# A four-layer graph network on one core: edges in chunks of 127 rows instead of 128

## The chip, the core and the metric

One core of a Trainium2 chip runs the whole kernel. The metric is the device time of one execution in microseconds (us); lower is better. Engines are TensorE (PE), VectorE (DVE), ScalarE (ACT), GpSimd (POOL) and SyncE (SP); SP and ACT also issue DMAs, and POOL issues the indirect ones.

## What is computed

Four layers over a graph of 12,500 nodes (48 features each) and 412,500 directed edges sorted by destination, some 33 per node. Each layer normalizes the rows, takes a relu, and adds a sum over incoming edges:

```python
h = relu(layernorm(x)); x = x + relu(segment_sum(w[e] * (h @ W)[src]) + b)
h = relu(layernorm(x)); x = x + segment_sum(w[e] * h[src])
h = relu(layernorm(x)); x = x + S(S(h)),  S(y) = segment_sum(w[e] * y[src])
h = relu(layernorm(x)); x = x + (1 + eps) * h + segment_sum(relu(h[src] + edge_attr[e]))
```

So there are four weighted sums over the edges and a fifth with edge features (`edge_attr`, 412,500 x 48 floats).

## The kernel before

**Chunks.** The edge list is cut into supers of `SUPER = 8 * 128 = 1024` edges: 128 partitions of 8 consecutive edges. A super is a slot `r` of a ring of four, and four supers are a round. 412,500 edges make `ROUNDS` = 101 rounds, `S` = 404 supers, of which `FULL` = 402 are full; the rest is 852 edges, `REST_P` = 106 partitions of 8 and `REST_J` = 4 edges. `prepare` loads sources, destinations and weights, turns them on PE and keeps them as tables `edge_ends` and `edge_w` of one column per super.

**One super.** ACT copies the super's indices and weights out of the tables (`stage_edges`, L554 to L558). POOL gathers 8 times 128 rows of `h` (192 bytes each) from HBM by index (`gather`, L573). DVE makes 8 selection matrices of 128 x 64 (`select_destinations`, L584): which of 64 nodes of a window each edge goes to, times its weight. PE multiplies rows and selections into a bank (`multiply`, L600), DVE adds the 48 x 64 result to `acc` (`add_window`, L613). POOL gathers the next super into a slot once its indices are staged and PE has multiplied the slot's last super; ACT stages it once its last rows have landed and its selections are made (`stage_next`, L564).

```python
            pool.wait_ge(idx_staged, i * RING + (r + 1))
            pool.wait_ge(multiplied, i * RING + (r + 1))
            for j in range(CHUNKS):
                pool.indirect_dma_start(rows[:, r, j, :], None, h_dram[:, :], ...
                ).then_inc(gathered[r], 16)
```

**Five sums.** The first 256 supers (`FIRST_ROUND` = 64 rounds) go another way in the four weighted sums: as dense matrices. The first sum, `building_sum`, makes them in 36 blocks (`BLOCKS`), from slots that POOL gathers for each block (L915, 112 partitions of 64 elements), stores them in HBM and multiplies them with `h`; beside it, the remaining `GATHER_ROUNDS` = 37 rounds are gathered as above, round u beside block u and the last one behind the blocks. The next three sums, `dense_sum`, load each block (14 pieces of 784 KB, L725) and multiply it (L736), and PE takes the four supers of one round in between; DVE adds the block at L747. The last of the 37 rounds comes behind the blocks. The fifth sum, `edge_sum` with features, gathers all 101 rounds; SP loads each super's 128 x 384 features into a ring of four slots as soon as PE has multiplied the slot's last super (L680), DVE adds them to the rows (L667), ACT takes the relu (L638). POOL fills the feature slots past the last edge behind its last gather (`memset`, L631), and SP loads the rest of 106 partitions and of one partition behind that (L691, L693). Between sums, `update` turns `acc`, normalizes, and stores `h` to HBM (L517).

Of the kernel before, what the change touches and what calls it, by code (L numbers as in the profile page):

```python
# [5 lines left out]
def gnn_kernel(nc, x, src, dst, edge_attr, edge_weight, weight, bias, eps, out):  # L6
# [23 lines left out]
    N, D = x.shape  # L30
# [3 lines left out]
    SUPER = CHUNKS * P  # L34
# [53 lines left out]
    with ctx:  # L88
        def sb(name, shape, dt=fp32):
            return ctx.enter_context(nc.sbuf_tensor(name, shape, dt))  # L90


        edge_w = sb("edge_w", [P, S, CHUNKS])
        edge_ends = sb("edge_ends", [P, S, 2, CHUNKS], int16)
# [20 lines left out]
        iota_now = sb("iota_now", [P, WINDOW])  # L115
# [6 lines left out]
        features = arena[:, 0:RING * CHUNKS * D].rearrange("p (r j d) -> p r j d", r=RING, j=CHUNKS)  # L122
# [16 lines left out]
        def prepare():  # L139
# [18 lines left out]
            turned = [banks[i][:, 0:HALF * P].rearrange("p (j s) -> p j s", j=HALF) for i in range(2)]  # L158
# [238 lines left out]
        def update(kind, first=False):  # L397
# [7 lines left out]
            with nc.Block() as block:  # L405
# [17 lines left out]
                if kind != "last":  # L423
                    @block.gpsimd
                    def _(pool):

                        pool.tensor_copy(iota_now[:, :], iota[:, 0:WINDOW])
# [106 lines left out]
        src_idx = sb("src_idx", [P, RING, CHUNKS], int32)  # L534
        dst_w = sb("dst_w", [P, RING, 2, CHUNKS])
        rows = sb("rows", [P, RING, CHUNKS, D])
        SELECTS = 2
        select = sb("select", [P, SELECTS, CHUNKS, WINDOW])
# [77 lines left out]
        def edge_sum(with_features=False):  # L616
# [3 lines left out]
            with nc.Fori(0, (widest >> WINDOW_BITS) + 1):  # L620
                with nc.Block() as block:
# [50 lines left out]
                    if with_features:  # L672
                        @block.sync
                        def _(sp):
                            wide = edge_attr[0:FULL * SUPER, :].rearrange("(s p j) d -> s p j d", p=P, j=CHUNKS)
# [6 lines left out]
                            for r in range(RING):  # L682
# [6 lines left out]
                                if r == FULL % RING:  # L689
                                    e0, e1 = FULL * SUPER, FULL * SUPER + REST_P * CHUNKS  # L690
                                    sp.dma_start(slot[0:REST_P, :, :], edge_attr[e0:e1, :]  # L691
                                                 .rearrange("(p j) d -> p j d", j=CHUNKS)).then_inc(part_loaded, 16)
                                    sp.dma_start(slot[REST_P:REST_P + 1, 0:REST_J, :], edge_attr[e1:E, :]  # L693
                                                 .rearrange("(p j) d -> p j d", p=1)).then_inc(part_loaded, 16)
                                    sp.wait_ge(part_loaded, 32)
# [383 lines left out]
        def building_sum():  # L1079
# [3 lines left out]
            with nc.Block() as block:  # L1083
# [30 lines left out]
                def _(act):  # L1114
# [14 lines left out]
                    evict_tile(act, BLOCKS - 1, last=True)  # L1129

# [72 lines left out]
```

## Time and profile before

| | before |
|---|---|
| median of 3 runs | 11910.51 us (11908.45 to 11914.3) |
| the profiled execution | 11930.12 us, span 11928.3 us |
| busy share of the span | PE 68%, PE weight load 54%, DVE 36%, ACT 19%, POOL 66% |
| mean granted PE clock | 0.802 |
| moved by DMA | 1929.36 MB, mean 162 GB/s |

The profile is of one execution; its own time stands 19.6 us (0.16%) above the median of the runs that were not profiled. Its sums lie one after the other: `building_sum` from about 150 to 3070 us, three times `dense_sum` to 4643, 6181 and 7698 us, and the sum with features from 7743 to 11905 us. An average over the span says little here: the first four sums keep PE at nine tenths and more, and the last one at under two tenths. So each stage is read for itself. POOL's busy time is that of its instructions alone; the 0.3 us that it needs between two of them are not in it.

### The profile page before, as it was taken

Reading aid. Unit: us, or ns where it says so; the run is one execution under the profiler, and the core shown is the slowest. Engines: PE = TensorE matmul, PEld = TensorE weight load, DVE = VectorE, ACT = ScalarE, POOL = GpSimd, SP = SyncE. Lnnn points to the kernel's source line nnn. Section 1 sums busy time; section 2 is a strip of 40 time slices with the busy share of each in tenths; the row PEclk is TensorE's granted clock in tenths of the full one; section 3 lists DMA queues with packets and bytes.
Section 4 is the critical chain, followed back from the end, with each engine's and each line's share of the span. In section 5 each row is a group of like instructions: output and inputs, shape, how many; then the busy total and the mean of one; then the engine's idle time right before and its main releaser. Section 6 shows DMA issues by size and latency. Waiting matters only on the chain. (4 is left out here: it accounts for less than half of the span.)

```text
span 11928.3 us, 232309 instructions
## 1 busy us (share of the span) xinstructions
PE 8100.5 (68%) x82262; PEld 6460.8 (54%) x82262; DVE 4309.3 (36%) x18178; ACT 2219.8 (19%) x5620; POOL 7860.5 (66%) x8150
## 2 busy tenths in 40 slices
PE   5999999999899998999989999811111111111112
PEld 4999999999666665666666666511111111111111
DVE  7777777777422222222222222222222222222222
ACT  3555555555100000000000000000000000000000
POOL 3444444444477776777777777677777777777776
PEclk8999999999899998999999999855555555555555
DMA  2444444444599997999989999711111111111111
GB/s 99 155 156 156 155 156 154 150 153 155 187 296 297 297 295 232 296 297 295 296 253 296 296 296 296 217 38 38 38 38 38 38 38 38 38 38 38 39 39 39
DMA packets 1141811, 1929.36 MB, mean 162 GB/s; under 512 B 164004, under 2 KB 1119859, under 8 KB 1121068
## 3 DMA queue, kind: packets, MB, share of 16 engines
q1 hardware_dynamic: 880501, 1717.33, 42.7%
q0 software_dynamic: 259872, 200.52, 8.3%
q8 instruction: 446, 7.31, 0.2%
q10 hardware_dynamic: 790, 2.55, 0.1%
q14 instruction: 202, 1.65, 0.0%
HBM read 1500.59 MB, written 419.16 MB: 161 GB/s over the span
## 5 line engine op out<-in xcount | busy, mean ns | idle before, releaser
L573 POOL DMA_INDIRECT rows<-h_rows,src_idx x7968 | 7652.8, 960 | 3175.0 <-issue 2387.6
L736 PE MATMUL bank<-arena,h_sb 128*48 128x224 f32 x21168 | 4081.9, 353 | 87.7 <-DMA arena<-dense 87.7
L600 PE MATMUL bank<-select,rows 128*48 128x64 f32 x15936 | 1407.4, 258 | 3463.3 <-DVE acc L613 2374.8
L736 PEld LDWEIGHTS bank<-arena,h_sb 128*48 128x48 f32 x21168 | 2577.7, 123 | 1435.5 <-DMA arena<-dense 88.2
L600 PEld LDWEIGHTS bank<-select,rows 128*48 128x48 f32 x15936 | 1302.4, 155 | 3598.5 <-issue 3520.5
L1005 ACT ACTIVATE arena<-bank 128x392 f32<-128x392 f32 x2016 | 1636.0, 931 | 1208.7 <-PE bank L991 1204.6
L584 DVE TENSOR_SCALAR select<-iota_now,dst_w 128x64 f32<-128x64 f32 x7968 | 1727.4, 313 | 120.4 <-issue 79.4
L1015 PE MATMUL bank<-arena,h_sb 128*48 128x56 f32 x28224 | 1592.2, 216 | 0.5 <-DVE acc L1027 0.4
L1015 PEld LDWEIGHTS bank<-arena,h_sb 128*48 128x48 f32 x28224 | 1475.4, 125 | 87.6 <-issue 6.4
L976 DVE TENSOR_SCALAR arena<-iota,arena 128x128 f32<-128x128 f32 x4032 | 1422.6, 354 | 116.4 <-issue 110.8
L613 DVE TENSOR_TENSOR acc<-acc,bank 48x64 f32 x996 | 212.7, 214 | 3304.5 <-PE bank L600 2915.5
L667 DVE TENSOR_TENSOR rows<-rows,arena 128x384 f32<-128x384 f32 x404 | 228.3, 565 | 2800.2 <-DMA rows<-h_rows,src_idx 2775.3
L991 PE MATMUL bank<-arena 64*128 64x98 f32 x16128 | 1166.9, 290 | 105.8 <-issue 102.5
L978 DVE TENSOR_SCALAR arena<-iota,arena 128x98 f32<-128x98 f32 x4032 | 1132.9, 281 | 0.0
L991 PEld LDWEIGHTS bank<-arena 64*128 64x128 f32 x16128 | 1021.4, 196 | 166.5 <-issue 110.6
L554 ACT ACTIVATE src_idx<-edge_ends 128x8 int32 (+1 forms) x996 | 203.1, 204 | 4294.5 <-DVE select L584 2388.7
L638 ACT ACTIVATE rows<-rows 128x384 f32<-128x384 f32 x404 | 211.0, 522 | 3828.3 <-DVE rows L667 3828.3
L915 POOL DMA_INDIRECT arena<-src,arena x72 | 67.8, 942 | 582.6 <-ACT arena L924 571.3
L747 DVE TENSOR_TENSOR acc<-acc,bank 48x224 f32 x108 | 40.9, 379 | 1039.4 <-PE bank L736 1039.4
L558 ACT ACTIVATE dst_w<-edge_w 128x8 f32 (+1 forms) x996 | 196.1, 197 | 0.0
L556 ACT ACTIVATE dst_w<-edge_ends 128x8 f32 (+1 forms) x996 | 195.3, 196 | 0.2 <-issue 0.2
L431 POOL MEMSET acc<- 48x12608 f32 x4 | 42.4, 10598 | 85.6 <-PE bank L417 47.2
(113 smaller groups left out, 760.7 us busy)
## 6 DMA issues: line engine op xcount, KB each, us to landing
arena<-dense SPq DMA_DIRECT2D x1512, 784.0 KB
dense<-arena SPq DMA_DIRECT2D x144, 2744.0 KB
rows<-h_rows,src_idx POOLq DMA_INDIRECT x7968
arena<-edge_attr SPq DMA_DIRECT2D x402, 192.0 KB, 2.4
h_rows<-h_sb SPq DMA_DIRECT2D x10, 1176.0 KB
x_sb<-x ACTq DMA_DIRECT2D x1, 2058.0 KB
out<-x_sb SPq DMA_DIRECT2D x2, 1029.0 KB
arena<-dst SPq DMA_DIRECT2D x3, 512.0 KB
```

What stands on the lines that cost most here:

```text
L573: pool.indirect_dma_start(rows[:, r, j, :], None, h_dram[:, :], bass.IndirectOffsetOnAxis(ap=src_idx[:, r, j:j + 1], axis=0),).then_inc(ga ...
L584: last = dve.tensor_scalar(select[:, r % SELECTS, j, :], iota_now[:, :], dst_w[:, r, 0, j:j + 1], dst_w[:, r, 1, j:j + 1] if weighted else ...
L600: last = pe.matmul(bank[0:D, 0:WINDOW], rows[:, r, j, :], select[:, r % SELECTS, j, :], start=(j == 0), stop=(j == CHUNKS - 1))
L613: dve.tensor_tensor(window, window, banks[r % 2 if two_banks else r][0:D, 0:WINDOW], ALU.add).then_inc(added, 1)
L638: act.activation(rows[:, r, :, :], rows[:, r, :, :], ACT.Relu)\
L667: dve.tensor_tensor(rows[:, r, :, :], rows[:, r, :, :], features[:, r, :, :], ALU.add).then_inc(summed, 1)
L736: last = pe.matmul(banks[4][0:D, 0:WIDE], h_sb[:, b * LOW + l, :], piece[:, l, :, :], start=(b == 0 and l == 0), stop=(b == PIECES - 1 and ...
L976: dve.tensor_scalar(hot_low[:, q % HOTS, m, :], iota[:, 0:P], tables[:, 0, j:j + 1], tables[:, 2, j:j + 1], ALU.is_equal, ALU.mult)
L978: last = dve.tensor_scalar(hot_high[:, q % HOTS, m, :], iota[:, 0:T], tables[:, 1, j:j + 1], None, ALU.is_equal, ALU.bypass)
L991: last = pe.matmul(HALF_BANKS[half][q % HOT_BANKS][:, T * m:T * (m + 1)], hot_low[of_half, q % HOTS, m, :], hot_high[of_half, q % HOTS, m, :],
L1005: act.activation(regions[:, k % 2, :, half, of_pairs].rearrange("p t m -> p m t"), HALF_BANKS[half][q % HOT_BANKS][:, 0:T * BANK_PAIRS] .r ...
L1015: last = pe.matmul(banks[4][0:D, 0:SUB], h_sb[:, t, :], regions[:, k % 2, t, :, :].rearrange("p h i -> p (h i)"), start=(t == 0), stop=(t ...
```

## The change

The partition count of a chunk becomes a constant of its own, `EDGE_ROWS = 127`, and all tables and buffers of the edges get 127 partitions. A super is then 1016 edges: 102 rounds, 408 supers, 406 of them full, and a rest of 4 edges (`REST_P` = 0, `REST_J` = 4). 256 supers still go the dense way, in the same 36 blocks of 128 partitions, so `GATHER_ROUNDS` becomes 38.

```diff
-    SUPER = CHUNKS * P
+    EDGE_ROWS = 127
+    SUPER = CHUNKS * EDGE_ROWS
...
-        edge_w = sb("edge_w", [P, S, CHUNKS])
-        edge_ends = sb("edge_ends", [P, S, 2, CHUNKS], int16)
+        edge_w = sb("edge_w", [EDGE_ROWS, S, CHUNKS])
+        edge_ends = sb("edge_ends", [EDGE_ROWS, S, 2, CHUNKS], int16)
...
-        src_idx = sb("src_idx", [P, RING, CHUNKS], int32)
-        dst_w = sb("dst_w", [P, RING, 2, CHUNKS])
-        rows = sb("rows", [P, RING, CHUNKS, D])
+        src_idx = sb("src_idx", [EDGE_ROWS, RING, CHUNKS], int32)
+        dst_w = sb("dst_w", [EDGE_ROWS, RING, 2, CHUNKS])
+        rows = sb("rows", [EDGE_ROWS, RING, CHUNKS, D])
...
-                            wide = edge_attr[0:FULL * SUPER, :].rearrange("(s p j) d -> s p j d", p=P, j=CHUNKS)
+                            wide = edge_attr[0:FULL * SUPER, :].rearrange("(s p j) d -> s p j d", p=EDGE_ROWS, j=CHUNKS)
...
-                                    sp.wait_ge(part_loaded, 32)
+                                    if REST_P:
...
+                                    if REST_J:
...
+                                    sp.wait_ge(part_loaded, 16 * ((REST_P > 0) + (REST_J > 0)))
...
                     evict_tile(act, BLOCKS - 1, last=True)
+                    with act.Fori(BLOCKS, GATHER_ROUNDS - 1) as i:
+                        for r in range(RING):
+                            stage_next(act, i, r, FIRST)
```

The same change of `P` to `EDGE_ROWS` is made for `select`, `iota_now`, the feature slots and the banks in which the tables are turned. Line numbers below the first lines move by one to six.

POOL, in the loop of the sum with features and behind it, before (`rows` takes the gathered rows, the memset fills unused feature slots):

```order
L573 DMA rows<-h_rows,src_idx 128x48 x8
L569 REGISTER_ALU
L573 DMA rows<-h_rows,src_idx 128x48 x8
L569 REGISTER_ALU
L573 DMA rows<-h_rows,src_idx 128x48 x8
L624 REGISTER_ALU
L624 COMPARE_AND_BRANCH
L631 MEMSET arena 128x384 x2
```

and now:

```order
L574 DMA rows<-h_rows,src_idx 127x48 x8
L570 REGISTER_ALU
L574 DMA rows<-h_rows,src_idx 127x48 x8
L570 REGISTER_ALU
L574 DMA rows<-h_rows,src_idx 127x48 x8
L625 REGISTER_ALU
L625 COMPARE_AND_BRANCH
L632 MEMSET arena 127x384 x2
```

The instructions of a round are the same in number and order; the row count of each gather is 127, and the loop runs once more.

SP, the feature loads of the last round of the loop and what follows, before:

```order
L680 DMA arena<-edge_attr 128x384
L677 REGISTER_ALU
L677 COMPARE_AND_BRANCH
L686 DMA arena<-edge_attr 128x384 x2
L691 DMA arena<-edge_attr 106x384
L693 DMA arena<-edge_attr 1x192
```

and now:

```order
L681 DMA arena<-edge_attr 127x384
L678 REGISTER_ALU
L678 COMPARE_AND_BRANCH
L687 DMA arena<-edge_attr 127x384 x2
L696 DMA arena<-edge_attr 1x192
```

The loads have 127 partitions, and the load of 106 partitions is gone.

ACT, the end of the last block of `building_sum`, where `stage_next` copies indices and weights for a coming super, before:

```order
L554 ACTIVATE src_idx<-edge_ends 128x8
L556 ACTIVATE dst_w<-edge_ends 128x8
L558 ACTIVATE dst_w<-edge_w 128x8
L554 ACTIVATE src_idx<-edge_ends 128x8
L556 ACTIVATE dst_w<-edge_ends 128x8
L558 ACTIVATE dst_w<-edge_w 128x8
L1083 UNCONDITIONAL_BRANCH
```

The branch of L1083 ends the sum's program. Now the end of that program reads:

```order
L555 ACTIVATE src_idx<-edge_ends 127x8
L557 ACTIVATE dst_w<-edge_ends 127x8
L559 ACTIVATE dst_w<-edge_w 127x8
L1133 REGISTER_ALU
L1133 COMPARE_AND_BRANCH
L1086 UNCONDITIONAL_BRANCH
```

A loop of one pass (L1133) stages four more supers, those of the round that is added behind the blocks.

## Rows read from the trace of the kernel before

**Rows 1.** The page: span; busy time of the engines; PE, POOL and clock in 40 slices.

```profile
span 11928.3 us, 232309 instructions
PE 8100.5 (68%) x82262; PEld 6460.8 (54%) x82262; DVE 4309.3 (36%) x18178; ACT 2219.8 (19%) x5620; POOL 7860.5 (66%) x8150
...
PE   5999999999899998999989999811111111111112
...
POOL 3444444444477776777777777677777777777776
PEclk8999999999899998999999999855555555555555
```

**Rows 2.** The gathers alone (L573): durations in ns, and idle time of POOL before them.

```profile
L573 POOL DMA_INDIRECT rows<-h_rows,src_idx x7968: 941/945/1468, 165.2 to 11888.6; - x200
...
  issue: 2387.6, 7833
  ACT src_idx L554: 785.3, 128
```

**Rows 3.** Timeline, first dense_sum: first and last gather, last block, last multiply and addition.

```profile
3151.51 0.97 POOL L573 DMA_INDIRECT rows<-h_rows,src_idx  x1 [20.85 <-ACT src_idx L554]
...
4621.23 0.38 DVE L747 TENSOR_TENSOR acc<-acc,bank 48x224 f32 x1 [9.66 <-PE bank L736]
...
4631.60 0.95 POOL L573 DMA_INDIRECT rows<-h_rows,src_idx  x1 [0.30 <-issue]
...
4637.57 1.91 PE L600 MATMUL bank<-select,rows 128*48 128x64 f32 x16 [6.35 <-DMA rows<-h_rows,src_idx]
4640.25 0.21 DVE L613 TENSOR_TENSOR acc<-acc,bank 48x64 f32 x1 [8.05 <-PE bank L600]
```

**Rows 4.** Timeline: additions of the last two blocks of the second dense_sum.

```profile
6118.56 0.38 DVE L747 TENSOR_TENSOR acc<-acc,bank 48x224 f32 x1 [9.65 <-PE bank L736]
...
6159.21 0.38 DVE L747 TENSOR_TENSOR acc<-acc,bank 48x224 f32 x1 [9.65 <-PE bank L736]
```

**Rows 5.** Timeline, end of building_sum: last block added, last gather, last multiply.

```profile
3051.12 0.20 DVE L1027 TENSOR_TENSOR acc<-acc,bank 48x56 f32<-48x56 f32 x1 [2.44 <-PE bank L1015]
...
3059.22 0.94 POOL L573 DMA_INDIRECT rows<-h_rows,src_idx  x1 [0.30 <-issue]
...
3065.44 1.91 PE L600 MATMUL bank<-select,rows 128*48 128x64 f32 x16 [6.65 <-DMA rows<-h_rows,src_idx]
```

**Rows 6.** Timeline, sum with features: first and last gather, rest's load, its addition.

```profile
7743.87 0.97 POOL L573 DMA_INDIRECT rows<-h_rows,src_idx  x1 [20.84 <-ACT src_idx L554]
...
11888.58 0.94 POOL L573 DMA_INDIRECT rows<-h_rows,src_idx  x1 [0.30 <-issue]
...
11889.98 0.31 SPq L691 DMA_DIRECT2D arena<-edge_attr  x1
...
11898.17 0.56 DVE L667 TENSOR_TENSOR rows<-rows,arena 128x384 f32<-128x384 f32 x1 [24.87 <-SPq L696]
```

**Rows 7.** The slot gathers of 112 partitions (L915): count, durations in ns.

```profile
L915 POOL DMA_INDIRECT arena<-src,arena x72: 921/930/977, 151.3 to 2853.9; - x72
L915 POOL DMA_INDIRECT arena<-edge_weight,arena x72: 923/964/989, 152.6 to 2855.2; - x72
```

**Rows 8.** DMA queues from 9000 to 11800 us: packets, MB, share of 16 engines.

```profile
DMA packets 109200, 107.51 MB, mean 38 GB/s; under 512 B 39312, under 2 KB 109200, under 8 KB 109200
q0 software_dynamic: 69888, 53.81, 11.3%
q1 hardware_dynamic: 39312, 53.69, 6.5%
arena<-edge_attr SPq DMA_DIRECT2D x273, 192.0 KB, 2.4
rows<-h_rows,src_idx POOLq DMA_INDIRECT x2184
```

**Rows 9.** DMA queues from 11889.9 to 11899 us, around the load of 106 partitions.

```profile
q1 hardware_dynamic: 110, 0.16, 4.8%
```

More of the change, by code:

```diff
@@ L113, in gnn_kernel @@
         acc = sb("acc", [D, ACC])
-        iota_now = sb("iota_now", [P, WINDOW])
+        iota_now = sb("iota_now", [EDGE_ROWS, WINDOW])
         base_now = sb("base_now", [1, S], int32)
@@ L121, in gnn_kernel @@
         pieces = arena[:, 0:SLOTS * PIECE].rearrange("p (b k f) -> p b k f", b=SLOTS, k=SUBS)
-        features = arena[:, 0:RING * CHUNKS * D].rearrange("p (r j d) -> p r j d", r=RING, j=CHUNKS)
+        features = arena[0:EDGE_ROWS, 0:RING * CHUNKS * D].rearrange("p (r j d) -> p r j d", r=RING, j=CHUNKS)
         def sem(name):
@@ L157, in prepare @@
             assert cut[0] <= ARENA
-            turned = [banks[i][:, 0:HALF * P].rearrange("p (j s) -> p j s", j=HALF) for i in range(2)]
+            turned = [banks[i][0:EDGE_ROWS, 0:HALF * P].rearrange("p (j s) -> p j s", j=HALF) for i in range(2)]
             turned_ends = banks[2][:, 0:3 * P].rearrange("p (i s) -> p i s", i=3)
@@ L425, in _ @@
                     def _(pool):
-                        pool.tensor_copy(iota_now[:, :], iota[:, 0:WINDOW])
+                        pool.tensor_copy(iota_now[:, :], iota[0:EDGE_ROWS, 0:WINDOW])
                         pool.tensor_copy(base_now[:, :], base_row[:, :])
@@ L531, in _ @@
                         pool.sem_clear(signal)
-        src_idx = sb("src_idx", [P, RING, CHUNKS], int32)
-        dst_w = sb("dst_w", [P, RING, 2, CHUNKS])
-        rows = sb("rows", [P, RING, CHUNKS, D])
+        src_idx = sb("src_idx", [EDGE_ROWS, RING, CHUNKS], int32)
+        dst_w = sb("dst_w", [EDGE_ROWS, RING, 2, CHUNKS])
+        rows = sb("rows", [EDGE_ROWS, RING, CHUNKS, D])
         SELECTS = 2
-        select = sb("select", [P, SELECTS, CHUNKS, WINDOW])
+        select = sb("select", [EDGE_ROWS, SELECTS, CHUNKS, WINDOW])
         idx_staged, dst_staged = sem("idx_staged"), sem("dst_staged")
@@ L690, in _ @@
                                     e0, e1 = FULL * SUPER, FULL * SUPER + REST_P * CHUNKS
[L691 to L694, printed above, removed]
-                                    sp.wait_ge(part_loaded, 32)
+                                    if REST_P:
+                                        sp.dma_start(slot[0:REST_P, :, :], edge_attr[e0:e1, :]
+                                                     .rearrange("(p j) d -> p j d", j=CHUNKS)).then_inc(part_loaded, 16)
+                                    if REST_J:
+                                        sp.dma_start(slot[REST_P:REST_P + 1, 0:REST_J, :], edge_attr[e1:E, :]
+                                                     .rearrange("(p j) d -> p j d", p=1)).then_inc(part_loaded, 16)
+                                    sp.wait_ge(part_loaded, 16 * ((REST_P > 0) + (REST_J > 0)))
                                 sp.sem_inc(features_loaded[r], 16)
```

## Prediction

> **What bounds the kernel now.** The page comes first [rows 1]. In slices 2 to 26 PE is busy eight or nine tenths, in the last fourteen one tenth, at the lower clock, while POOL stands at seven tenths. The chain of waits names no line with more than 0% here, so the bound is read stage by stage, in the timeline, from POOL's gathers.
>
> The view of the gathers alone tells why seven tenths is full [rows 2]. A gather is busy for 945 ns (median), and in nearly all cases (7833 of 7968) the idle time before it is "issue", 2387.6 us in all, 0.305 us each: it waited for nothing. The period of a gather is 1.25 us. Only 128 gathers waited, for ACT's indices, 785.3 us in all.
>
> In the first `dense_sum` the first gather starts at 3151.51 and the last ends at 4632.55 [rows 3]: 1481.0 us for 37 rounds of 32, or 1.2508 us each. POOL never stops, and the sum's last multiply waits 6.35 us for the last rows, to start 5.0 us after that gather's end. POOL sets the end. PE is close behind: blocks are added 40.65 us apart [rows 4], against 32 x 1.2508 = 40.0 us for POOL's round, but PE has 36 blocks (1463 us) and POOL 37 rounds.
>
> In the sum with features POOL works from 7743.87 to 11889.52 [rows 6], 4145.7 us for 3232 gathers: 1.283 us each, 10.26 a super, 41.05 a round. POOL bounds this third of the kernel alone.
>
> In `building_sum` PE bounds until its last block is added at 3051.1, and the last round follows: last gather at 3059.22, last multiply at 3065.44, which waited for its rows [rows 5].
>
> **The change, part by part.**
>
> *More gathers.* Before, the four weighted sums have 37 rounds and the last 101: (4 x 37 + 101) x 32 = 7968 gathers. Now (4 x 38 + 102) x 32 = 8128, that is 160 more. The sums see them so:
> - each `dense_sum`: POOL already sets its end, so one round adds its whole 32 x 1.2508 = 40.0 us; three times: +120.0;
> - `building_sum`: the added round can be staged only behind the round that ends the sum now, since a slot's next gather needs that slot's multiply. Nothing covers it: +40.0;
> - the sum with features: +41.0.
>
> Together **+201.0 us**. Nothing is taken off against it: the rows gathered even grow, from 7968 x 128 = 1,019,904 to 8128 x 127 = 1,032,256, as 256 supers of 1016 edges leave 2048 more edges to the gathers.
>
> *The price of one gather on POOL.* No row shows a gather of 127 rows. The nearest are those of 112 rows [rows 7]: 930 and 964 ns by their medians, against 945 for 128. Sixteen rows less moved the price by -15 to +19 ns, so a price per row can't be seen, and one row less gives nothing. But both counts divide by 16, and 127 does not. How the rows are dealt out is in the packets [rows 8]: 69,888 packets over 2184 gathers are 32 each. Of the window's 39,312 small ones, 16 x 2184 are the gathers' and 16 x 273 those of the feature loads (39,312 in all, exactly). So a gather is 16 packets of 8 rows and 16 small ones that signal. With 127 rows the sharing must be another, and the price is open to both sides. Lower: if most of the 945 ns is spent per engine served (the same at 7 and at 8 rows each), fewer engines cost less; the floor is the bare 0.3 us between instructions. Higher: if what counts is how many rows one engine gets, the step from 7 to 8 is at most 945 - 930 = 15 ns, and 127 on one engine would be 119 x 15 = 1785 ns more. I take the price as it is, 945 ns, because the nearest rows on both sides of 127 lie within 20 ns of it, and keep both ends as rivals.
>
> *Later landings.* The gathers' share is 11.3% of 16 engines over 2800 us, 2.32 us of engine time each [rows 8], now spread over sixteen. On one engine it would take up to 2.2 us longer to land. In the loops that is covered: a super's rows are wanted three supers (some 30 us) before POOL needs the slot again, and landing takes 5.0 us [rows 3]. Five sums end on a landing: 5 x 2 = **+10 us**. If the rows are spread as now, it is nothing.
>
> *The feature loads.* The 273 full loads of the window have 39,312 packets, 144 each: 128 rows and 16 signals [rows 8]. The load of 106 partitions, with that of one partition beside it, has 110 [rows 9]: 106 + 1 rows leave 3 signals, two and one. So 106 = 2 x 53 was carried by two engines, and 127 has no divisor but 1. Each load of 127 partitions then goes through one engine. By the Trainium skill ("DMA: Bandwidth & Descriptors", on why a DMA increments its semaphore by 16) the number of engines is the largest divisor, up to 16, of the slowest dimension, 127 partitions giving one; the trace agrees with its three signals. The time of a row: 6.5% x 16 x 2800 / 273 = 10.67 us of engine time a load, 83 ns a row, when sixteen engines work at once; 4.8% x 16 x 9.1 us / 107 = 65 ns when two do. So 127 rows on one engine take 8.3 to 10.6 us. That engine also carries its part of the gathers, 8 x 2.32 / 16 = 1.16 us a super. Sum 9.4 to 11.7 us a super, against POOL's 10.26. I take 65 ns, the row with few engines at work: 9.4 us, hidden with 0.8 us to spare, since the loads run up to four supers ahead. If that cover is gone, the sum with features goes at the engine's pace (rival A).
>
> *The end.* Before, the load of 106 partitions stood behind POOL's fill: 11898.17 - 11889.52 = 8.65 us from the last gather to the addition [rows 6]. Now 4 edges are loaded, and the landing of the last gather, 5.0 us, comes last: **-3 us**. ACT's four added stagings run beside POOL; PE, DVE and ACT have the same instructions on 127 partitions, and their time doesn't go by partitions. These are nothing.
>
> **Sum:** 11930.1 (the profiled execution) + 201.0 + 10 - 3 = 12138. The median stands 19.6 us under the profiled time, so 12,118, and I say **12,120 us**, 1.8% slower.
>
> **Rivals.**
>
> *A. The features' engine becomes the bound.* At 83 ns a row, 408 supers x 11.75 us = 4794 us replace 4146: +648, and the four other sums' +160: 11930 + 808 - 20 = 12,720. For it: the price of the many full loads. Against: that price is from sixteen engines pulling at once. The rule named above is what brings it about, here as the mechanism of loads queued on one engine; it decides as soon as a row costs over 72 ns ((10.26 - 1.16) / 127).
>
> *B. A gather becomes cheaper on POOL: faster.* Fewer engines to serve per gather. It decides, against no change, from a price 0.03 us lower. Then the next bounds come up: in the sum with features the one engine at 9.4 us, 408 x 9.4 = 3835, -311 us. In the weighted sums the added round stays behind the blocks. At a period of 1.0 us it takes 2 + 32 + 8 = 42 us behind the last block (first multiply, gathers, landing with product and addition), where 19 follow it now (4621.2 to 4640.3 [rows 3]): +23 three times. In `building_sum` 14 us lie between the last block and the last multiply [rows 5], and it would be 42: +28. Sum -214: 11930 - 214 - 20 = 11,700. With one engine alone at 63 ns a row it is 11,600. For it: 7 or 8 rows an engine cost the same, so the price isn't in the rows. Against: a gather makes 16 signals now, and if all sixteen engines still signal, nothing is saved. The same page has it so for DMAs of GpSimd: all sixteen engines post their increment whatever the shape; no row here shows it for an odd count.
>
> *C. A gather becomes dearer on POOL.* Rows for one engine are written one after the other, 15 ns each. POOL's period rises at once to every sum it bounds: each 0.1 us costs (3 x 1216 + 3264) x 0.1 = 691 us. At +0.25 us it is 12,120 + 1728 = 13,850. At the upper end, +1.785, the period is 3.04: +2216 in each `dense_sum`, +5884 with features (3264 x 3.07 against 4146), +980 in `building_sum` (1216 x 3.04 + 144 slot gathers x 1.25 = 3877, against 2895 from the first gather [rows 2] to the last [rows 5]): about 25,400 us. For it: the 15 ns between 112 and 128 rows. Against: the other pair of 112 rows is 19 ns dearer than 128, so the step may be nothing.
>
> *D. The rows are still dealt over sixteen engines, eight to each and seven to the last.* Then the layout does nothing to the gathers and only the added rounds count: 12,110, inside the forecast.
>
> **How the numbers follow.** The forecast with D has 0.31, A 0.11, B 0.29 (of it 0.03 within 0.2%, and 0.03 below 11,590), C up to +0.25 us 0.12, C beyond it 0.17. A measurement of this kernel can tell 0.2%, 24 us, from no change. Faster is 0.26, same 0.03, slower 0.31 + 0.11 + 0.12 + 0.17 = 0.71. Cases of both signs lie in the range; the forecast's own, with the landings and the extra rounds as they may fall, is 12,090 to 12,160. The range from 11,590 to 13,850 leaves out the far end of C and a little of B, 0.20.
>
> **What would show it.** Right: gathers at 940 to 950 ns median with 0.30 us before them, 8128 of them; three `dense_sum` stages each 40 us longer; features in 128 packets a load (127 rows, one signal), 9 to 10 us from issue to landing, and DVE's wait at the feature addition still put down to the gathered rows. Rival A shows as that wait put down to SP's loads. B and C show in the median of the gather alone, D in 32 packets per gather still. The forecast is wrong if the gather's median leaves 945 by more than 30 ns to either side, or if DVE waits for features.

## The result, and the profile after

After the change the kernel takes **28579.42 us** (median of 3 runs, 28574.35 to 28581.66), against 11910.51: a ratio of 2.399 (95%: 2.394 to 2.405). The forecast of 12,120 and its range are far off; the upper end of rival C, about 25,400, is the nearest figure in the prediction.

The page of the kernel after, to be read against [rows 1]:

```profile
span 28579.8 us, 233811 instructions
PE 9687.5 (34%) x82582; PEld 7535.1 (26%) x82582; DVE 6669.6 (23%) x18362; ACT 2242.7 (8%) x5684; POOL 20981.5 (73%) x8310
...
PE   6777774444443444443444443000000000000000
...
POOL 5666666777776777777777777777777777777777
PEclk7888886777776777776777776555555555555555
```

POOL's line is as full as before, but PE's now shows gaps in the dense sums as well: POOL bounds every stage. What one gather costs is in the view of its line, beside [rows 2]:

```profile
L574 POOL DMA_INDIRECT rows<-h_rows,src_idx x8128: 2533/2541/3151, 169.0 to 28544.1; - x199
...
  issue: 7201.1, 8124
  ACT src_idx L555: 66.0, 4
```

There are 8128 gathers, as forecast, but each takes 2541 ns where it took 945. The idle time before them is still "issue", yet three times the 2387.6 us of before: 8124 times the usual 0.305 are 2478 us, and 4723 us are new. The timeline of POOL in the sum with features shows where they lie; the last column is the idle time before each gather:

```profile
24997.77 2.54 POOL L574 DMA_INDIRECT rows<-h_rows,src_idx  x1 [0.30 <-issue]
25000.62 2.55 POOL L574 DMA_INDIRECT rows<-h_rows,src_idx  x1 [0.30 <-issue]
25006.66 2.54 POOL L574 DMA_INDIRECT rows<-h_rows,src_idx  x1 [3.50 <-issue]
25009.50 2.54 POOL L574 DMA_INDIRECT rows<-h_rows,src_idx  x1 [0.30 <-issue]
25012.35 2.86 POOL L574 DMA_INDIRECT rows<-h_rows,src_idx  x1 [0.30 <-issue]
25015.52 2.54 POOL L574 DMA_INDIRECT rows<-h_rows,src_idx  x1 [0.31 <-issue]
...
25032.95 2.54 POOL L574 DMA_INDIRECT rows<-h_rows,src_idx  x1 [3.50 <-issue]
```

Once in eight gathers, 26.29 us apart, POOL stands still for 3.50 us, though it waits for no signal of the program. What it waits for is worked out behind the run pause127. In the dense sums, where the DMA engines also carry the blocks, the same gap is longer:

```profile
15000.57 2.55 POOL L574 DMA_INDIRECT rows<-h_rows,src_idx  x1 [0.30 <-issue]
15009.98 2.54 POOL L574 DMA_INDIRECT rows<-h_rows,src_idx  x1 [6.87 <-issue]
```

The DMA queues from 22000 to 26000 us, beside [rows 8], tell how the rows are dealt out:

```profile
q0 software_dynamic: 136869, 39.19, 32.1%
q1 hardware_dynamic: 19584, 29.85, 2.3%
...
rows<-h_rows,src_idx POOLq DMA_INDIRECT x1222, 5.8
```

136,869 packets over 1222 gathers are 112 each instead of 32, and 39.19 MB over 1222 are 32,070 bytes instead of 24,640. The records of the single packets resolve it. The first column is the start in us from the span's start, then queue, duration in ns and bytes; these are the large ones of one gather:

```
24989.675  q0  439  4224
24990.111  q0  164  4224
24990.271  q0  171  4224
24990.435  q0  214  4224
24990.643  q0  214  4224
24990.852  q0  167  3264
```

5 x 4224 + 3264 = 24,384 bytes are all 127 rows of 192, one packet after the other: one engine. Beside them lie 90 packets of 88 or 68 bytes, six for each of the 15 other engines, 5 x 88 + 68 = 508 = 127 x 4 bytes: 127 entries of four bytes for an engine that gets no row. With 16 signals that makes 6 + 90 + 16 = 112 packets and 24,384 + 15 x 508 + 64 = 32,068 bytes. Sixteen times 127 entries are written for a gather, where 16 x 8 were before.

The features came out nearly as forecast. 19,584 packets over 153 loads are 128 each, 127 rows and one signal on one engine. A row takes 65 ns in the median and 76 in the mean, a load 9.6 us, and the loads are hidden: DVE's addition waited for gathered rows 406 times, and for features only at the very end.

```profile
L668 DVE TENSOR_TENSOR rows<-rows,arena x408: 551/558/632, 17886.2 to 28552.1; 127x384 f32<-127x384 f32 x136
...
  DMA rows<-h_rows,src_idx: 8807.0, 406
  SPq L699: 48.4, 1
```

**Where the time went.** POOL's gathers and the idle time before them are 20775.7 + 7267.1 = 28042.8 us of the span; before they were 7652.8 + 3175.0 = 10827.8 of 11928.3. Busy time grew by 13,123 us: 160 more gathers at 0.95 are 152, and 8128 x 1.596 (2541 - 945 ns) are 12,972. "Issue" grew by 4814 us, 4723 of it in the stalls, and the waits for ACT's indices fell from 785 to 66. All else on POOL shrank by 564 us, nearly all of it the wait of the slot gathers for ACT (571 us before, 11 now): `building_sum` is now bound by POOL too, and the next sum's first copy on POOL starts at 4880 us instead of 3072. The three dense sums take 4337, 4307 and 4283 us, where they took 1517 to 1571, and the last sum, from 17,808 us, takes 10,772 instead of 4230.

### The profile page after: what moved, and what is told of

It reads as the page before. It is cut to its first block and busy times, and to the rows that moved or that the text cites. A ratio compares the mean times of both kernels' runs of the same rounds, so it can differ in the third digit from the quotient of the medians.

```text
span 28579.8 us, 233811 instructions
## 1 busy us (share of the span) xinstructions
PE 9687.5 (34%) x82582; PEld 7535.1 (26%) x82582; DVE 6669.6 (23%) x18362; ACT 2242.7 (8%) x5684; POOL 20981.5 (73%) x8310
## 3 DMA queue, kind: packets, MB, share of 16 engines
q10 hardware_dynamic: 790, 2.55, 0.0%
## 5 line engine op out<-in xcount | busy, mean ns | idle before, releaser
L574 POOL DMA_INDIRECT rows<-h_rows,src_idx x8128 | 20775.7, 2556 | 7267.1 <-issue 7201.1
L601 PE MATMUL bank<-select,rows 127*48 127x64 f32 x16256 | 1929.3, 312 | 18223.8 <-DMA rows<-h_rows,src_idx 8266.6
L601 PEld LDWEIGHTS bank<-select,rows 127*48 127x48 f32 x16256 | 1737.9, 198 | 18491.5 <-issue 16425.0
L739 PE MATMUL bank<-arena,h_sb 128*48 128x224 f32 x21168 | 4693.0, 388 | 87.6 <-DMA arena<-dense 87.6
L739 PEld LDWEIGHTS bank<-arena,h_sb 128*48 128x48 f32 x21168 | 2875.1, 138 | 1771.0 <-issue 541.2
L585 DVE TENSOR_SCALAR select<-iota_now,dst_w 127x64 f32<-127x64 f32 x8128 | 2941.0, 770 | 115.7 <-issue 82.2
L979 DVE TENSOR_SCALAR arena<-iota,arena 128x128 f32<-128x128 f32 x4032 | 2517.6, 627 | 65.1 <-issue 59.5
L668 DVE TENSOR_TENSOR rows<-rows,arena 127x384 f32<-127x384 f32 x408 | 229.6, 563 | 8855.4 <-DMA rows<-h_rows,src_idx 8807.0
L981 DVE TENSOR_SCALAR arena<-iota,arena 128x98 f32<-128x98 f32 x4032 | 2232.3, 554 | 0.0
L1018 PEld LDWEIGHTS bank<-arena,h_sb 128*48 128x48 f32 x28224 | 1644.7, 136 | 104.1 <-issue 40.1
L639 ACT ACTIVATE rows<-rows 127x384 f32<-127x384 f32 x408 | 213.1, 522 | 10366.9 <-DVE rows L668 10366.9
```

Source lines behind the costliest of these rows:

```text
L585: last = dve.tensor_scalar(select[:, r % SELECTS, j, :], iota_now[:, :], dst_w[:, r, 0, j:j + 1], dst_w[:, r, 1, j:j + 1] if weighted else ...
L601: last = pe.matmul(bank[0:D, 0:WINDOW], rows[:, r, j, :], select[:, r % SELECTS, j, :], start=(j == 0), stop=(j == CHUNKS - 1))
L639: act.activation(rows[:, r, :, :], rows[:, r, :, :], ACT.Relu)\
L668: dve.tensor_tensor(rows[:, r, :, :], rows[:, r, :, :], features[:, r, :, :], ALU.add).then_inc(summed, 1)
L739: last = pe.matmul(banks[4][0:D, 0:WIDE], h_sb[:, b * LOW + l, :], piece[:, l, :, :], start=(b == 0 and l == 0), stop=(b == PIECES - 1 and ...
L979: dve.tensor_scalar(hot_low[:, q % HOTS, m, :], iota[:, 0:P], tables[:, 0, j:j + 1], tables[:, 2, j:j + 1], ALU.is_equal, ALU.mult)
```

## Experiments

Expectations stand as they were written before each run. Kernels with a ratio were timed in turn with the kernel before; the others are one profiled run. "Idle" is POOL's idle time before a gather.

### wide_gather: the new layout, gathers of 128 rows

The tables, selections and sums keep 127 partitions; only the gather moves 128 rows, the last by an index that is always 0.

```diff
+                    pool.memset(src_idx[:, :, :], 0)
...
-        src_idx = sb("src_idx", [EDGE_ROWS, RING, CHUNKS], int32)
+        src_idx = sb("src_idx", [P, RING, CHUNKS], int32)
...
-        rows = sb("rows", [EDGE_ROWS, RING, CHUNKS, D])
+        rows = sb("rows", [P, RING, CHUNKS, D])
...
```

> The changed layout (127 rows a chunk, 408 supers, feature loads of 127 partitions), but each gather moves 128 rows, the last of them row 0 of h, which nothing reads. Theory 1 (depth: POOL pays some 13.4 ns for each row that the fullest DMA engine gets, and 127 rows go to one engine): the gather's median is back at 945 ns, DVE's selections are back near 313 ns from 770, POOL's stall every eight gathers is gone, and the time is 12,090 to 12,160 us, the added rounds alone, if the feature loads on one engine stay hidden. Rival A of the prediction (the features' engine bounds the last sum): 12,600 to 12,800 us, and DVE's feature addition waits for SP's loads. Theory 3 (the cost comes from the 127-partition tables and the layout, not from the gathers' row count): still near 28,500 us.

12054.39 us, ratio 1.0128 (1.0111 to 1.0145).

```profile
L575 POOL DMA_INDIRECT rows<-h_rows,src_idx x8128: 941/944/1473, 169.1 to 12015.6; - x199
...
  issue: 2425.6, 7955
```

The same 8128 gathers, with the features in loads of 127 partitions, cost 154 us more than the kernel before, 1.3% (the time is 36 us under the least that was expected of this run); the whole rest hangs on the one row that is missing from each gather. By stage, in the profiled executions, `building_sum` ends 48 us later and the three dense sums take 132 us more together, near the forecast's 40 each. The last sum is 55 us shorter though it has a round more; late_add (below) bears on that.

### rows126: another count that sixteen doesn't divide

Against the kernel after:

```diff
-    EDGE_ROWS = 127
+    EDGE_ROWS = 126
```

> Chunks and gathers of 126 rows (412 supers, 8288 gathers). 126 = 14 x 9. Theory 1 (depth, the number of engines being the largest divisor up to 16): 14 engines of 9 rows, gather 945 + 13 = 958 ns, no regular stall, time 11,910 + 320 x 1.25 + 8288 x 0.013 = about 12,400 us. Theory 2 (every row count that isn't a multiple of 16 takes a slow way that costs by the row): 2.5 us a gather and 28,000 to 29,500 us.

12620.96 us, ratio 1.0603 (1.0586 to 1.0621), gathers of 989 ns (median) and no stall. So it isn't every odd share that is slow: 126 = 14 x 9 costs 44 ns, not 1600. The forecasts of 958 ns and 12,400 us were too low. A gather has 14 packets of 1728 bytes (9 rows) and two of 36 bytes: 14 engines carry rows, and the other two get nine entries of four bytes.

### sweep_a: eight widths in one super

In the layout before, the eight gathers of a super move 128, 126, 124, 122, 120, 119, 113 and 64 rows.

```diff
-            for j in range(CHUNKS):
-                pool.indirect_dma_start(
-                    rows[:, r, j, :], None, h_dram[:, :],
-                    bass.IndirectOffsetOnAxis(ap=src_idx[:, r, j:j + 1], axis=0),
+            pool.indirect_dma_start(rows[0:128, r, 0, :], None, h_dram[:, :], bass.IndirectOffsetOnAxis(ap=src_idx[0:128, r, 0:1], axis=0)).then_inc(gathered[r], 16)
+            pool.indirect_dma_start(rows[0:126, r, 1, :], None, h_dram[:, :], bass.IndirectOffsetOnAxis(ap=src_idx[0:126, r, 1:2], axis=0)).then_inc(gathered[r], 16)
...
```

The rows left out are not fetched; `rows` is set to zero once at the kernel's start, here and in the runs below that leave rows out.

> The kernel before with its eight gathers of a super at 128, 126, 124, 122, 120, 119, 113 and 64 rows, each on a line of its own; the rows left out are not fetched, so that part of the sums is missing. Theory 1, 838 ns + 13.4 ns a row of depth, with the largest divisor up to 16 as the number of engines (16, 14, 4, 2, 15, 7, 1, 16, so 8, 9, 31, 61, 8, 17, 113, 4 rows deep): medians of 945, 959, 1253, 1655, 945, 1066, 2352 and 892 ns. Theory 2 (slow by the row off multiples of 16): 945, then 2526, 2500, 2473, 2446, 2433, 2352, and 945 or less for 64. Gathers that share POOL's program do not change each other's price in either.

The lines of 128, 126, 124, 122, 120, 119, 113 and 64 rows, in this order:

```profile
L573 POOL DMA_INDIRECT rows<-h_rows,src_idx x996: 950/960/1470, 166.6 to 14119.0; - x200
...
L574 POOL DMA_INDIRECT rows<-h_rows,src_idx x996: 999/1006/1163, 167.9 to 14120.3; - x200
...
L575 POOL DMA_INDIRECT rows<-h_rows,src_idx x996: 1281/1293/1481, 169.3 to 14121.6; - x200
...
L576 POOL DMA_INDIRECT rows<-h_rows,src_idx x996: 1675/1687/1702, 170.9 to 14123.2; - x200
...
L577 POOL DMA_INDIRECT rows<-h_rows,src_idx x996: 990/997/1196, 172.9 to 14125.2; - x200
...
L578 POOL DMA_INDIRECT rows<-h_rows,src_idx x996: 1104/1111/1309, 174.2 to 14126.5; - x200
...
L579 POOL DMA_INDIRECT rows<-h_rows,src_idx x996: 2363/2370/2630, 175.6 to 14127.9; - x200
...
L580 POOL DMA_INDIRECT rows<-h_rows,src_idx x996: 912/919/933, 178.3 to 14130.6; - x200
```

The order isn't that of the rows: 113 cost 2370 ns, 120 cost 997. Divide each count by its largest divisor up to 16: 120 = 15 x 8, 126 = 14 x 9, 119 = 7 x 17, 124 = 4 x 31, 122 = 2 x 61 and 113 = 1 x 113. From 997 ns at 8 rows an engine the price then rises to 1006 at 9, 1111 at 17, 1293 at 31, 1687 at 61 and 2370 at 113: (2370 - 997) / 105 = 13.1 ns a row, and each of the points lies within 5 ns of that line. 127 would be 997 + 119 x 13.1 = 2556, and 2541 is what it takes in the kernel after. Sixteen engines are cheaper at the same depth, 960 against 997. Each width stands at one place of the super here, but the place isn't what counts: in kernels of their own (below) 113 rows take 2353 ns at all eight places and 122 rows 1658, in the median.

### cut127: the layout before, gathers cut to 127 rows

The sweep's edit with 127 in all eight; the edge of row 128 of each gather is left out of the sums.

> The kernel before (128 rows a chunk, 404 supers, feature loads of 128 partitions), but each gather moves only its first 127 rows; the 128th is not fetched, so one edge in 128 is missing in the gathered sums. It is the converse of the run with 128-row gathers in the new layout. Theory 1 (depth): all of the change's loss is in the gathers, median 2541 ns, stall of 3.2 us before a super's eighth gather, and about 28,580 - 160 x 3.25 = 28,060 us. Theory 3 (layout): 11,900 us.

28052.78 us. Lines L573 to L580 are the gathers one to eight of a super:

```profile
L578 POOL DMA_INDIRECT rows<-h_rows,src_idx x996 | 2552.2, 2562 | 303.9 <-issue 303.9
...
L580 POOL DMA_INDIRECT rows<-h_rows,src_idx x996 | 2529.8, 2540 | 4964.4 <-issue 4964.4
```

With the row count of the gather alone changed, nearly the whole loss is there. Here each gather has a line of its own, and the stall stands before the eighth alone: 4964.4 / 996 = 4.98 us against 0.30 before the others.

### cut113, deep7, deep6, cut122, mixed: when does POOL stall?

The same edit with 113 rows in all eight; with 128 in the first and 127 in seven; with 128 in two and 127 in six; with 122 in all. `mixed` is the layout of wide_gather with 127 rows in the first four gathers and 128 in the others.

> As before with each gather cut to 113 rows, also a prime (rows 113 to 127 are not fetched). Price by depth: 838 + 13.4 x 113 = 2352 ns. The stall tells two theories apart. Ring of descriptors (1024 to an engine, filled by gathers of rows + 1): 114 a gather, eight gathers are 912, so the stall moves to the ninth gather, that is through the super, about once in 9 gathers. Bound to the super (something that resets with the super's semaphore): still before the eighth of each super. Bound to speed (only back-to-back gathers over some length stall): the same as for 127 or none.

> The kernel before with the first gather of each super at 128 rows and the other seven at 127 (row 127 of those is not fetched). 9 + 7 x 128 = 905 descriptors of an engine a super. Ring theory: the stall comes after some 1024 descriptors, a gather later in each super than in the last, about once in 8.9 gathers. Super theory: before the eighth gather of each super. In the run with four deep and four flat gathers no gap was over 0.9 us, which speaks against a plain ring; if the stall needs eight deep ones in one super, there is none here. Time: 7968 x 1.25 replaced by 6972 x 2.845 + 996 x 1.25, stages bound by POOL, 24,500 to 26,500 us.

> The kernel before with the first two gathers of each super at 128 rows and six at 127 (row 127 of those is not fetched). Stalls so far: once in eight gathers with 8 deep of 127, 8 deep of 113, and 7 deep + 1 flat; none with 4 + 4. Store theory (descriptors of an engine are counted up to about a thousand, and when the count is reached POOL waits for all that is under way): 6 x 128 + 2 x 9 = 786 a super, so a stall once in 10 to 11 gathers. Rate theory (only so many deep gathers in a row outrun the DMA engines; two flat ones in between give it back): no gap over 1 us. Time: 24,000 less 996 x 1.6, 22,300 to 22,900 us with little or no stall.

> The kernel before with each gather cut to 122 rows (the others are not fetched). 122 = 2 x 61: two engines, 61 rows deep. Price by the run with eight widths: 1687 ns. Store theory: 62 x 8 = 496 a super, a stall of about 3 us once in 16 gathers. Rate theory: a gather every 1.99 us puts 31 descriptors a microsecond on each engine, against 45 in the change and 33 in the run with four deep of eight, which had no stall: none here. Time 11,900 + 0.743 x (3 x 1184 + 3232) = 16,900 us.

> The changed layout with the first four gathers of each super at 127 rows and the last four at 128. The gathers: 2541 and 945 ns in both theories of the price. The stall: in the change POOL stands 3.2 us longer once in eight gathers. If that is a store of descriptors of fixed size that fills (127 + 1 slots of each engine a gather, eight of them 1024), four gathers of 128 and four of 9 take 548 slots a super, and the stall comes once in 1.87 supers, so after 14 or 16 gathers in turn, drifting through the super. If it belongs to the super (its waits and semaphores), it stays at once in eight gathers, always before the same gather. Time by the first: about 12,120 + 4064 x 1.6 = 18,600 us plus some 540 stalls of 3 us, 20,000 to 21,000 less what PE's bound stages hide.

| kernel | us | gathers, mean ns | mean idle (issue) at its longest, us | where |
|---|---|---|---|---|
| cut127 | 28052.78 | 2556 | 4.98 | before the 8th |
| cut113 | 25087.91 | 2358 | 3.58 | before the 1st |
| deep7 | 24237.39 | 967; 2546 | 2.80 | before the 2nd |
| deep6 | 21002.02 | 968; 2548 | 0.99 | before the 4th |
| cut122 | 16877.38 | 1671 | 0.49 | before the 1st, in `building_sum` alone |
| mixed | 18015.81 | 954; 2550 | 0.3 | no gap over 0.9 but waits for ACT's indices |

Elsewhere each has the usual 0.30. `mixed` was expected at 20,000 to 21,000 and came out at 18,016, and deep6 at 22,300 to 22,900 and came out at 21,002: with four or six deep gathers in eight the stall is gone or small. In deep6 it shows in the first four sums alone, before 467 gathers; in the last sum no gap is over 0.31. The 0.49 of cut122 is 40 gaps in `building_sum`, one a block, and behind that sum it has none, which is as expected for 61 rows an engine. Both theories of cut113 and deep7 missed the place: by the one it drifts through the super, by the other it stays before the eighth gather; it stands still, but before the first and the second. A store that turns over each time a fixed number of entries is written, whatever the supers are, is refuted by that.

### seven and pause127: by count, by pace, or once per super?

`seven` is cut127 without the eighth gather of each super (its chunk is multiplied as it stands), with the waits lowered to match. `pause127` is cut127 with work for POOL between the gathers:

```diff
             pool.indirect_dma_start(rows[0:127, r, 0, :], ...
+            pool.memset(pad[:, :], 0.0).then_inc(paused, 1)
+            pool.wait_ge(paused, i * (RING * CHUNKS) + r * CHUNKS + 1)
+            pool.sem_inc(begun, 1)
...
```

> Layout of the kernel before, gathers cut to 127 rows, and only seven of them per super: the eighth chunk of every super is multiplied as it stands and not gathered. Theory of the count (the store turns over after eight gathers of 127 rows): the stall comes once in eight gathers, so its place moves by one from super to super and all seven lines show the same idle time, 0.3 + 3.2/8 = 0.7 us each in the mean. Theory of the super (the stall hangs on the program's own signals, one per super): it comes once in seven, always before the same line, 3.5 us there and 0.3 before the six others. Time about 24,600 us by both.

> Layout of the kernel before, all gathers cut to 127 rows, and POOL sets 32 columns of a scratch tile to zero and waits for that after each gather, which by the 0.23 us of its 64-column copy should put x = 0.2 to 0.4 us more between two gathers (the edges of row 128 of each gather are left out of the sums). Theory of the pace (something gives back what a deep gather uses at one per 3.29 us on average, and the stall is POOL being stopped to that pace): the stall shrinks by 8x, to 0.0 to 1.6 us once in eight, and the time stays at 28,050, within 200 us, up to x = 0.4. Theory of the turn (a fixed price at every eighth gather, whatever happens between): the stall stays at 3.2 us in the last sum and the time grows by 7968 x, to 29,600 to 31,200.

`seven` took 24148.41 us:

```profile
L574 POOL DMA_INDIRECT rows<-h_rows,src_idx x996 | 2538.2, 2548 | 303.7 <-issue 303.7
L573 POOL DMA_INDIRECT rows<-h_rows,src_idx x996 | 2536.3, 2546 | 4014.9 <-issue 3949.2 <-ACT src_idx L555 65.7
...
20008.31 2.54 POOL L579 DMA_INDIRECT rows<-h_rows,src_idx  x1 [0.30 <-issue]
20014.33 2.54 POOL L573 DMA_INDIRECT rows<-h_rows,src_idx  x1 [3.48 <-issue]
...
20037.66 2.54 POOL L573 DMA_INDIRECT rows<-h_rows,src_idx  x1 [3.70 <-issue]
```

The stall now comes once in seven and always before the first: the theory of the count is refuted as it was written, and what the stall hangs on comes once per super.

`pause127` took 32418.2 us. The pause came out longer than expected: 0.14 us for the memset and 0.93 instead of 0.30 of idle time, 0.77 more between two gathers.

```profile
20000.69 0.15 POOL L600 MEMSET pad<- 128x32 f32 x1
20004.20 2.56 POOL L603 DMA_INDIRECT rows<-h_rows,src_idx  x1 [3.36 <-issue]
...
20010.94 0.14 POOL L576 MEMSET pad<- 128x32 f32 x1
20012.01 2.56 POOL L579 DMA_INDIRECT rows<-h_rows,src_idx  x1 [0.93 <-POOL pad L576]
```

By the theory of the pace a pause over 0.4 us leaves no stall; there still is one of 3.36 - 0.93 = 2.4 us. The pace is refuted. Nor does the fixed price hold as written, which had 3.2 us and 7968 x 0.77 = 6140 us more; it is 4365 more. The memset and the gap behind it, 0.15 + 3.36, are the 3.50 without a pause: the pause before the stalled gather is swallowed by it, as where POOL waits for something that comes at a time of its own. (Before the gathers on both sides of it the mean idle time is 0.1 and 0.3 us above the others'.)

**What ends the stall.** The trace also records every increment of a gather's semaphore, so the time of each landing. In all seven kernels that stall, the stalled gather starts a fixed time after one landing. For the last sum (deep6: the sums before it):

| kernel | stalled gather | the landing | from it to the start, ns |
|---|---|---|---|
| after, cut127 | 8th | of the 7th | 594 to 596 |
| pause127 | 8th | of the 7th | 599 to 600 |
| seven, cut113 | 1st | of the last super's last gather | 600 to 615 |
| deep7 | 2nd | of the last super's last gather | 606 to 612 |
| deep6 | 4th | of the last super's last gather | 610 to 760 |

So POOL waits until that gather has landed: the landings come anywhere from 5.4 to 11 us after the start in the kernel after, and the next start follows them. The length of the stall follows from it. In the kernel after, a super's seventh gather lands 5.46 us after its start in the last sum and 7.87 us in the mean of the sums before, whose DMAs also carry the blocks: 5.46 + 0.59 - 2.55 = 3.50 us of standing still, and 5.91 in the mean of the others, where 5.93 is measured.

**Where it comes.** One rule fits the places. A gather puts to an engine one entry for each row that the fullest engine gets, and one for the signal: 128 for 127 rows, 114 for 113, 9 for 128. Let there be room for 1023 entries, given back a super at a time, the oldest first, once the last gather that was issued of it has landed. Then the seventh gather of 127 rows brings a super to 896 and the eighth to 1024, one too many, and POOL waits for the seventh. In deep6 a super is 786, the next one's fourth gather brings the two to 1060, and POOL waits for the last gather of the first. Worked through with the starts and landings of the traces (slot gathers at 8 entries), the rule puts all 6399 stalls of the seven kernels at their gather and none elsewhere, and none in `mixed`, cut122, sweep_a, wide_gather, rows126 and the kernel before; any room from 970 to 1023 does so, and 1024 fails. (Gaps that these six have are others: the 40 of cut122, which follow no landing at 0.6 us, 42 of 0.36 to 0.87 us, and one of 1.47 us in rows126.) It was fitted to the traces after the runs. No run was made to test it, and the gathers of a super share a semaphore as well, so which of the two counts isn't told apart.

### late_add: DVE's addition moved off a gather's start

Not on the 127 rows, but on a row of the kernel before: in its last sum some gathers take 1.2 us and more, namely those that start while DVE adds the features. POOL and DVE at such a place:

```profile
9007.80 0.94 POOL L573 DMA_INDIRECT rows<-h_rows,src_idx  x1 [0.31 <-issue]
9009.05 1.24 POOL L573 DMA_INDIRECT rows<-h_rows,src_idx  x1 [0.30 <-issue]
...
9008.91 0.56 DVE L667 TENSOR_TENSOR rows<-rows,arena 128x384 f32<-128x384 f32 x1 [7.65 <-DMA rows<-h_rows,src_idx]
```

The addition starts as soon as the super's last rows land, which is where a gather begins. In the last sum of the kernel before 314 gathers take over 1.15 us, and all 314 start within an addition. The edit lets DVE make the last two of its eight selections behind that wait, so that the addition starts some 0.4 us later:

```diff
...
+                if j == CHUNKS - late:
+                    dve.wait_ge(gathered[r], i * (16 * CHUNKS) + 16 * CHUNKS)
+                    dve.wait_ge(features_loaded[r], i * 16 + 16)
...
-                                    select_destinations(dve, i, r, not with_features)
+                                    select_destinations(dve, i, r, not with_features, 2 * with_features)
...
-                                    dve.wait_ge(gathered[r], i * (16 * CHUNKS) + 16 * CHUNKS)
-                                    dve.wait_ge(features_loaded[r], i * 16 + 16)
```

> The kernel before, nothing left out: in the sum with features DVE makes the last two of a super's eight selections behind its wait for the gathered rows instead of ahead of it, so the feature addition starts some 0.4 us later against POOL's gathers. Theory 4 (a gather that starts while that addition runs takes 0.3 us longer; in the profile of before one gather in eight is 1.24 to 1.30 us long and starts 0.1 us after the addition does; in the run with 128-row gathers in the new layout the addition fell 0.2 us after a gather's start and no gather was long): 404 x 0.3 = 121 us less, 11,780 us, ratio 0.990. If the length of that gather comes from elsewhere (the feature loads, the ninth gather after a wait): no change, 11,890 to 11,910.

11832.62 us against 11897.61, ratio 0.9945 (0.9931 to 0.9958): half a per cent, small but clear of the interval.

```profile
9000.84 0.42 DVE L587 TENSOR_SCALAR select<-iota_now,dst_w 128x64 f32<-128x64 f32 x2 [4.06 <-DMA rows<-h_rows,src_idx]
9001.17 0.55 DVE L668 TENSOR_TENSOR rows<-rows,arena 128x384 f32<-128x384 f32 x1
...
9000.78 0.95 POOL L573 DMA_INDIRECT rows<-h_rows,src_idx  x1 [0.30 <-issue]
9002.03 0.95 POOL L573 DMA_INDIRECT rows<-h_rows,src_idx  x1 [0.30 <-issue]
```

The addition now begins and ends between two starts of a gather, and the long gathers are gone: the mean over all gathers falls from 960 to 947 ns, and the last sum's gathers need 4042 us instead of 4146. Those 104 us are of the profiled runs; without a profile the gain is 65 us, half of what was expected. Why the collisions cost less there isn't shown. wide_gather's shorter last sum fits the same reading: there a super's rows land later against POOL's gathers, and only 25 gathers of that sum are long, where 314 were.

## Why the prediction was wrong

**The step that failed** is "the price of one gather on POOL", where the text says "I take the price as it is, 945 ns, because the nearest rows on both sides of 127 lie within 20 ns of it". Rows of 112 and 128 are near 127 only as numbers. For the mechanism they are at its other end, 7 and 8 rows an engine against 127, and the text had just said so ("both counts divide by 16, and 127 does not"). The measured price is 2541 ns.

**A second step failed** with it, in *Later landings*: "In the loops that is covered", which asks only when a slot is needed again. In the loop of the last sum a super's last gather now lands 5.5 us after its start, where the kernel before adds its rows 2.4 us after that start, and it isn't covered: once a super POOL itself waits for a landing. These stalls are 4723 us.

**Rival C** had the mechanism, rows for one engine written one after the other. Its price of 15 ns a row was near the 13.1 that the sweep shows: 1785 ns more by the one, 1596 by the other. With the measured price its own sum gives some 23,850 us (11,910 and, for the dense sums, the sum with features and `building_sum`, 5940 + 5250 + 750). (By its own terms its +5884 is +5874.) The rest to 28,579 are the stalls, 4723 us, which no rival had. Yet it had 0.17 of the chance, and what spoke against it was the 19 ns by which the other pair of 112 rows was dearer, a difference between two tables and not between two depths.

**More gathers**: right. 8128 of them; wide_gather puts the layout at +154 us against +201 forecast. In the profiled executions +48 and +132 are in the first four sums (40 and 120 forecast), and the last sum has -55 for +41, with fewer collisions.

**Later landings**, +10 us at the ends of the sums: not seen. The last gather of a weighted sum lands 2.9 to 3.0 us after its end, where it was 4.9 to 5.1. The engine carries the 24 KB of the gather shown above in 1.34 us.

**The feature loads**: one engine, 128 packets and hidden, as forecast, but the row was sized too low. 65 ns is its median; the mean is 76 ns in the kernel after and 72 in wide_gather, where the loads alone take 9.1 us of each super's 10.0. There, at POOL's old pace, the cover was all but gone, yet DVE waited for gathered rows 406 times and for the last loads once, so Rival A is refuted. The largest divisor as the number of engines, which the Trainium skill states ("DMA: Bandwidth & Descriptors", on why a DMA increments its semaphore by 16), holds for loads and gathers alike in these runs, and so does its statement that all sixteen engines post their increment for a DMA of GpSimd: 16 signals a gather.

**Rival B** is refuted. Each engine beyond the one that carries the rows gets an entry of four bytes per row, so nothing is saved by fewer engines. At eight rows fifteen engines are even dearer than sixteen (997 against 960 ns). **Rival D** is refuted by the 112 packets.

**The end**: the addition that [rows 6] shows starts 3.05 us behind the last gather's end, where it was 8.65; -5.6 instead of -3.

**The stall.** Shown: POOL waits for the landing of an earlier gather, 594 to 760 ns before the start of the gather that it holds up, in all 6399 cases; it comes at a fixed place of the super. Refuted are a store that turns over by count alone and one that is given back at a fixed pace. That a store of some thousand entries is given back a super at a time fits every place, but is argued from the traces and not tested. That the stalled gather of seven, cut113 and deep7 starts some 0.6 us after DVE's addition needs no cause of its own: both follow the same landing.

## What to carry to other kernels

Before a partition count is changed under an indirect DMA of GpSimd, divide it by its largest divisor up to 16: that is how many rows one engine gets, and here each costs POOL 13 ns, while POOL can't hide it if it is the bound. Keep such gathers at multiples of 16 rows and pad the index list, as wide_gather does, rather than the other way round. Where they must be deep, expect POOL to stop besides: with eight gathers of 127 rows a super it stood once a super, with seven as well, with four not at all. And where a forecast needs the price of a case that no row shows, the nearest row is the one nearest in the quantity that the mechanism names, not in the number that the code changes.

## What the runs showed of the hardware

- With one engine carrying a gather, the fifteen others still work through four-byte entries, one a row: 32,068 bytes and 112 packets for 24,384 bytes of rows.
- With gathers of some hundred rows an engine, POOL stops once a super until an earlier gather has landed, and goes on 0.6 us later.
- DVE is held up while POOL prepares such a gather. Its selections (L585) take 770 ns in the mean and up to 2112, where L584 took 313 and up to 576, and the one-hots of `building_sum` (L979) 627 where they took 354:

```profile
L585 DVE TENSOR_SCALAR select<-iota_now,dst_w x8128: 233/303/2112, 203.8 to 28552.0; 127x64 f32<-127x64 f32 x199
```

  The median is still 303, and in wide_gather, with gathers of 944 ns, the longest is 573. That is an instruction that must wait until the gather's is over: of the 2845 selections over 600 ns, 2842 end within 0.1 us of a gather's end. None of the 2119 that start in a gather's first 0.4 us is held, and nearly all that start 0.7 to 1.9 us behind its start are. The Trainium skill ("SBUF — State Buffer", who interferes with whom) has it so: of a DVE and a GpSimd instruction that need the same ports, the one that starts first keeps them and the other is fully blocked. The blocking until the other's end agrees with the trace; that the first 0.4 us of a gather hold nothing says that POOL takes what DVE needs only later in it. No run here took the ports away from either, so that it is the ports isn't shown.
- The other way round, a gather that starts during DVE's addition of two SBUF tensors takes 0.3 us longer (1.24 against 0.94), and moving the addition by some 0.4 us takes that away: of 314 long gathers in the last sum none is left.
